# Wide stores of the split projections, another order of the prologue, and late maximum units in pairs

## What was changed

1. **Stores.** The scratch is (4 units, 12 slots, 128 rows, 256 tokens). The columns of the projections are packed so that the row is (column, head of the pair, pair). A part is stored over all 128 partitions at once: high twice (q, k; three copies each), mid twice (two copies each), low once for q and k together. Five DMAs in place of twelve. The loads are three as before; those of `QT` now write every second partition from rows 4 KB long that stand 8 KB apart.
2. **Prologue.** SP's order is another; `load(0)` and `load(1)` stand between the stores, the wait for `m_row[0]` is gone. The two value slots are filled by ACT (two instructions each, by way of the semaphore v_made) and no more by DVE; DVE does `normalise(4)` and `normalise(5)` ahead of `rest_make(2)`, `rest_make(3)`. ACT does `ox_copy(4)` ahead of `high_copy(3)`. PE's second `turn_over` is 4 matmuls in place of 8 and stands behind `qk_project(4)`.
3. **Late pairs.** Where beats 0 and 1, or 6 and 7, of a local iteration hold one late maximum unit each, both are done behind the second beat: both masks, then both sets of scores. That holds for 10 pairs (one in iterations 0 and 1 each, two in 2 to 5).
4. **Value products.** In local iterations PV_A stands behind beat 7 (6 before), and at beat 1 PV_B comes ahead of the projection of unit i+5 on PE and ACT.

```diff
-Q_SLOTS = ((0, 1, 2), (3, 4), (5,))
-K_SLOTS = ((1, 3, 5), (0, 4), (2,))
-STORED = 64
+TWICE, LOW_AT = (((0, 3, 1), (8, 11, 1)), ((4, 6, 1), (7, 12, 4))), (3, 7, 3)
+STORED = (32, 32, 16)
 class Local:
-    QK, PV_B, OT, VM, OX, PV_A, Y = 1, 1, 3, 3, 5, 6, 7
+    QK, PV_B, OT, VM, OX, PV_A, Y = 1, 1, 3, 3, 5, 7, 7
-        parts = nc.dram_tensor("stack_parts", (4, 2, 2, 6, 64, S), BF16, kind="Internal").ap()
+        parts = nc.dram_tensor("stack_parts", (4, 12, P, S), BF16, kind="Internal").ap()
...
+                def max_late_pair(n):
+                    for m in (n, n + 1):
+                        max_open(m)
+                        max_late_mask(m)
+                    for m in (n, n + 1):
+                        max_late_scores(m).then_inc(m_ps, 1)
...
+                def late_pair(i, k):
+                    if is_cross(i) or k not in (0, 6):
+                        return False
+                    ns = list(max_range(i, k)) + list(max_range(i, k + 1))
+                    return len(ns) == 2 and ns[1] < 8 * B and ns[0] % 8 in (4, 6)
+                def beat(i, k):
+                    scores(i, k)
+                    if late_pair(i, k):
+                        return
+                    if k > 0 and late_pair(i, k - 1):
+                        max_late_pair(max_range(i, k - 1)[0])
+                        return
                     for m in max_range(i, k):
                         max_unit_mms(m)
...
                 pe.wait_ge(xT_sb, 4)
-                turn_over(8)
                 x_turn(5, bank(7)).then_inc(xT_ps, 1)
                 qk_project(4, bank(5))
+                pe.wait_ge(xT_sb, 6)
+                turn_over(4)
...
+                def v_slot(e):
+                    act.wait_ge(s_ws, 1)
+                    nc.scalar.activation(V[:, e].rearrange("p a m c -> p (a m c)"), ones[:, 0:1].to_broadcast([P, 3 * PAIRS * 4 * VW]),
+                                         ACT.Copy, scale=0.0).then_inc(v_made, 1)
+                    act.wait_ge(v_made, 2 * e + 1)
+                    nc.scalar.copy(V[:, e, :, 0:4:3, HD], ones[:, 0:2 * 3 * PAIRS].rearrange("p (a m) -> p a m", m=2)).then_inc(v_made, 1)
                 high_copy(1, bank(1))
+                v_slot(0)
...
+                ox_copy(4, bank(6), S, 2 * S)
                 high_copy(3, bank(4))
-                ox_copy(4, bank(6), S, 2 * S)
                 ox_copy(5, bank(7), S, 2 * S)
                 raw_copy(4, bank(5))
+                v_slot(1)
...
-                link(nc.vector.memset(V[:, 0], 0.0))
-                link(nc.vector.memset(V[:, 0, :, 0:4:3, HD:HD + 1], 1.0))
+                link(nc.vector.memset(bias3[:], 0.0))
+                link(nc.vector.memset(onesb[:], 1.0))
+                normalise(4)
+                normalise(5)
                 rest_make(2, bank(3))
                 rest_make(3, bank(4))
...
-                    for j in range(2):
-                        for n, slots in enumerate((Q_SLOTS[part], K_SLOTS[part])):
-                            step = slots[1] - slots[0] if len(slots) > 1 else 1
-                            sp.dma_start(parts[u % 4, n, j, slots[0]:slots[-1] + 1:step].rearrange("s p t -> p s t"),
-                                         src[64 * j:64 * j + 64, n, u % 2 * S:(u % 2 + 1) * S].unsqueeze(1).to_broadcast(
-                                             [64, len(slots), S])).then_inc(part_out[part][u % 2], 16)
+                    if part < 2:
+                        for n, (lo, hi, step) in enumerate(TWICE[part]):
+                            sp.dma_start(kept[lo:hi:step].rearrange("s p t -> p s t"),
+                                         t[:, n].unsqueeze(1).to_broadcast([P, 3 - part, S])).then_inc(part_out[part][u % 2], 16)
+                    else:
+                        lo, hi, step = LOW_AT
+                        sp.dma_start(kept[lo:hi:step].rearrange("s p t -> p s t"), t).then_inc(part_out[2][u % 2], 16)
...
-                        sp.dma_start(QT[48 * j:48 * j + 48, u % SLOTS, j].rearrange("p r t -> p (r t)"),
-                                     parts[u % 4, 0, j].rearrange("s (c r) t -> (s c) (r t)", r=PAIRS)).then_inc(st_in[u % SLOTS], 16)
+                        sp.dma_start(QT[j:ROWS:2, u % SLOTS, j].rearrange("p r t -> p (r t)"),
+                                     kept[0:6].rearrange("s (c j r) t -> (s c) j (r t)", j=2, r=PAIRS)[:, j]
+                                     ).then_inc(st_in[u % SLOTS], 16)
...
                 store(1, 0)
+                store(1, 1)
                 load(0)
-                store(1, 1)
                 store(1, 2)
+                store(2, 0)
+                load(1)
                 query_row(2)
-                store(2, 0)
                 store(2, 1)
-                load(1)
+                store(3, 0)
                 store(2, 2)
-                for part in range(3):
-                    store(3, part)
+                store(3, 1)
+                load(2)
+                store(3, 2)
                 query_row(3)
-                sp.wait_ge(m_row[0], 16)
-                load(2)
                 load(3)
```

More of the change, by code:

```diff
@@ L258, in max_open, with max_late_mask, max_late_scores @@
                         pe.wait_ge(m_max, n - 2)
+                def max_late_mask(n):
+                    o = bank(3 + n % 3)
+                    nc.tensor.matmul(o.rearrange("p (x s) -> p x s", s=P)[:, :, W:P], identb[:],
+                                     tri_q[:].unsqueeze(1).to_broadcast([P, 4, W]),
+                                     start=True, stop=False, skip_group_check=True)
+                def max_late_scores(n):
+                    u, k = max_unit(n)
+                    o, s = bank(3 + n % 3), u % SLOTS
+                    r = slice(0, ROWS + 1)
+                    for x in range(4):
+                        pr, j = 2 * (k - 4) + x // 2, x % 2
+                        for cc in range(2):
+                            k0 = W * (1 + cc)
+                            last = nc.tensor.matmul(o[W * cc:W * cc + W, x * P:(x + 1) * P],
+                                                    QT[r, s, j, pr, k0 + W:k0 + 2 * W],
+                                                    KT[r, s, pr, k0:k0 + P],
+                                                    start=False, stop=(x == 3), skip_group_check=True)
+                    return last
                 def max_unit_mms(n):
@@ L278, in max_unit_mms, with scores @@
                     else:
[L279 to L293 removed]
+                        max_late_mask(n)
+                        last = max_late_scores(n)
+                    last.then_inc(m_ps, 1)
+                def max_late_pair(n):
[4 more added lines that the diff above has]
+                        max_late_scores(m).then_inc(m_ps, 1)
+                def scores(i, k):
                     n = before(i) + k
@@ L439, in iteration @@
                         beat(i, k)
-                        if k == at.QK and made is not None:
+                        if at is Cross and k == at.QK and made is not None:
                             if i >= 2:
@@ L445, in iteration @@
                             pv(i - 1, 1, bank(BX))
+                        if at is Local and k == at.QK and made is not None:
+                            if i >= 2:
+                                pe.wait_ge(y_done, i - 1)
+                            qk_project(made, bank(BY))
                         if k == at.OT and i >= 1:
@@ L526, in _ @@
                     max_unit_mms(n)
-                pe.wait_ge(s_dc, V_ALL)
+                pe.wait_ge(s_dc, CONST_ALL)
                 pe.wait_ge(v_sb, 1)
@@ L581, in v_copy @@
                     if u < 2:
-                        act.wait_ge(s_dc, (V_READY, V_ALL)[u])
+                        act.wait_ge(v_made, 2 * (u + 1))
                     else:
@@ L653, in iteration @@
                             o_copy(i - 1, bank(BX))
+                        if at is Local and k == at.QK and made is not None:
+                            raw_copy(made, bank(BY))
                         if k == at.VM and i + 1 < UNITS:
@@ L1187, in store @@
                 def store(u, part):
[L1188 to L1195 removed]
+                    sp.wait_ge((high_done, mid_done, low_done)[part], u + 1)
@@ new lines, in store @@
+                    t = (high, mid, low)[part][:, :, u % 2 * S:(u % 2 + 1) * S]
+                    kept = parts[u % 4]
+                    if part < 2:
[5 more added lines that the diff above has]
+                        sp.dma_start(kept[lo:hi:step].rearrange("s p t -> p s t"), t).then_inc(part_out[2][u % 2], 16)
@@ L1270, in _arrays @@
     f = {k: _np.asarray(v) for k, v in inputs.items()}
-    order = _np.array([(2 * pr + j) * HD + c for j in range(2) for c in range(HD) for pr in range(PAIRS)])
+    order = _np.array([(2 * pr + j) * HD + c for c in range(HD) for j in range(2) for pr in range(PAIRS)])
     wqkv = f["L0_attn_w_qkv"]
```

37 lines of the change are left out of this document (9 added, 28 removed).

## What the kernel has to compute

```python
x = x + local_attention(layernorm(x))      # chunks of 64 queries over 128 keys, causal
x = x + cross_attention(layernorm(x), ctx) # 256 queries over 256 keys, masked, with biases
x = x + ffn(layernorm(x))                  # ternary weights, rows rounded to 8 bits, depthwise conv of 3 taps, silu
# attention: scores = q @ k.T / sqrt(8); softmax(scores) @ v; then an output projection
```

## Where the time went without the edit

| | before |
|---|---|
| time, median of 3 runs | 321.65 us (319.15 to 323.3) |
| the profiled execution | 319.63 us |
| its span | 317.9 us |
| PE busy | 283.1 us, 89% |
| DVE busy | 223.8 us, 70% |
| ACT busy | 165.2 us, 52% |
| POOL busy | 142.3 us, 45% |
| prologue up to iteration 1 | 0 to 58.6 us |
| local iterations 1 to 7 | 58.6 to about 150 us |

### Its profile

How to read it: one execution, slowest core, us unless ns; L and a number is a source line. 1 busy time by engine, 2 the same in 40 slices (tenths; PEclk the granted TensorE clock), 3 DMA queues, 4 the chain that set the end, 5 groups by cost and what they waited for, 6 DMA issues and landing times.

```text
span 317.9 us, 8708 instructions
## 1 busy us (share of the span) xinstructions
PE 283.1 (89%) x3310; PEld 181.0 (57%) x3315; DVE 223.8 (70%) x562; ACT 165.2 (52%) x329; POOL 142.3 (45%) x219
## 2 busy tenths in 40 slices
PE   6519295999999999999999999999988988999993
PEld 2405164777787777777566655556544454544541
DVE  7846271458667666988787778687775359999674
ACT  2311023454565565557776776677677762333432
POOL 7754397274685684674967530000026303442000
PEclk9978676899999999999999999999999999999999
DMA  5465649457584663554645645300000000000001
GB/s 172 87 153 121 165 94 255 117 114 211 176 237 119 194 158 91 143 136 93 161 108 129 168 92 144 107 3 3 1 2 1 2 1 2 26 17 18 22 22 33
DMA packets 36376, 30.98 MB, mean 97 GB/s; under 512 B 4812, under 2 KB 32364, under 8 KB 36208
## 3 DMA queue, kind: packets, MB, share of 16 engines
q1 hardware_dynamic: 35464, 30.00, 37.7%
q10 hardware_dynamic: 872, 0.44, 0.5%
HBM read 16.53 MB, written 13.63 MB: 95 GB/s over the span
## 4 chain that ended last, share of the span: by engine, by line
PE 65%; DVE 11%; SPq 11%; issue 4%; ACT 4%; DMA 3%; ACTq 1%; POOL 0%; DVEq 0%
SPq L1193 9%; PE ps L338 9%; PE ps L303 8%; PE ps L268 7%; PE ps L403 7%; PE ps L351 5%; PE ps L314 4%; PE ps L286 3%; PE ps L309 2%; PE ps L378 2%; ACT probs L598 2%; PE ps L362 2%; PE ps L272 2%; PE ps L276 2%; DVE probs L839 2%
## 5 line engine op out<-in xcount | busy, mean ns | idle before, releaser
L759 DVE TENSOR_REDUCE negm<-ps 128x2 bf16<-128x512 f32 (+1 forms) x192 | 123.7, 690 | 60.4 <-PE ps L276 27.1
L598 ACT ACTIVATE probs<-ps 128x512 f32<-128x512 f32 x192 | 105.8, 608 | 42.8 <-PE ps L314 30.3
L303 PE MATMUL ps<-QT,KT 98*128 98x512 bf16 x128 | 47.5, 382 | 4.3 <-ACT probs L598 4.1
L268 PE MATMUL ps<-KT,QT 97*128 97x256 bf16 x256 | 47.5, 272 | 0.5
L403 PE MATMUL ps<-tapw,xqT 128*128 128x512 f32 x96 | 44.1, 592 | 0.3 <-issue 0.2
L268 PEld LDWEIGHTS ps<-KT,QT 97*128 97x128 bf16 x256 | 23.8, 98 | 14.9 <-DVE negm L759 2.8
L338 PE MATMUL ps<-probs,V 128*32 128x256 f32 x512 | 30.9, 382 | 0.7 <-ACT probs L598 0.7
L1006 POOL TENSOR_TENSOR ve<-mv,eps 128x2 f32<-128x2 f32 x8 | 1.6, 197 | 64.0 <-DVE mv L796 64.0
L1061 POOL TENSOR_SCALAR_AFFINE_SELECT probs<-probs 128x512 f32<-128x512 f32 x32 | 21.2, 663 | 14.9 <-ACT probs L598 14.9
L636 ACT ACTIVATE probs<-ps 128x512 f32<-128x512 f32 x16 | 9.6, 598 | 33.2 <-PE ps L403 31.0
L403 PEld LDWEIGHTS ps<-tapw,xqT 128*128 128x128 f32 x96 | 18.2, 190 | 15.0 <-issue 14.3
(11 more groups left out here) (137 smaller groups left out, 503.4 us busy)
## 6 DMA issues: line engine op xcount, KB each, us to landing
stack_parts<-high SPq DMA_DIRECT2D x64, 96.0 KB
QT<-stack_parts SPq DMA_DIRECT2D x32, 192.0 KB
KT<-stack_parts SPq DMA_DIRECT2D x16, 384.0 KB
stack_parts<-mid SPq DMA_DIRECT2D x64, 64.0 KB, 2.3
stack_parts<-low SPq DMA_DIRECT2D x64, 32.0 KB, 1.9
CT<-in_ctx_t_dram SPq DMA_DIRECT2D x1, 1024.0 KB, 7.6
out_dram<-probs SPq DMA_DIRECT2D x16, 64.0 KB, 1.5
tapw<-in_taps_dram SPq DMA_DIRECT2D x1, 768.0 KB, 6.3
```

Source lines behind the costliest of these rows:

```text
L268: last = nc.tensor.matmul(o[:, j * S:(j + 1) * S], QT[r, s, j, pr, t * P:(t + 1) * P], KT[r, s, pr, :], start=True, stop=True)
L303: last = nc.tensor.matmul(o.rearrange("p (j q) -> p j q", j=2), KT[r, s, pr, kt * P:(kt + 1) * P], QT[r, s, :, pr, :], start=True, stop=True)
L598: nc.scalar.activation(probs[:, k, :], bank(n % 3), ACT.Exp, scale=SCALE).then_inc(s_exp, 1)
L759: nc.vector.tensor_reduce(dst, src, AX.X, ALU.max, negate=True).then_inc(m_max, 1)
```

## Expected

The prediction took SP's DMA issues to bound the prologue and PE the local iterations. 319.63 - 13.0 (stores and prologue) - 2.0 (pairs) = 304.6 us, 306.6 by the median; forecast 305.5, range 300.5 to 311.

## On the chip

New time over old: 0.952, so faster.

| | before | changed |
|---|---|---|
| median time, us | 321.29 (4 runs, 319.15 to 323.3) | 305.47 (4 runs, 304.28 to 308.15) |
| ratio to before, 95% | | 0.952 (0.943 to 0.961) |
| profiled execution, us | 319.63 | 308.15, the slowest of its four |
| its span, us | 317.9 | 306.4 |

The forecast was 305.5 us in a range of 300.5 to 311. Two later series of the same kernel gave 304.73 us, ratio 0.943 (0.932 to 0.953), and 305.56 us, ratio 0.951 (0.946 to 0.956). Medians are of all runs of a series; the ratios leave out a run more than 1.5% above the fastest of its kernel (one each in experiments 2, 5, 6 and 12, whose medians would fall by 0.7 to 1.0 us without it). Two more executions of the changed kernel were profiled, of 305.75 us ("the second profile") and of 308.19 us ("the third").

A forecast was written before the change was run, and what follows sets the result against it.

The forecast's parts named there:

- What bounds the kernel: Whole kernel: a prologue bound by SP issuing DMAs, about 0.65 us a store, then local iterations bound by PE.
- afterwards there is slack: After the prologue: unit 4's stack, wanted near 60 us, can be in place by 48.
- The walk: Prologue followed DMA by DMA at assumed prices: iteration 1 starts at 44.9 in place of 58.63, 13.7 us less.
- part 1: Stores and prologue: 28 issues fewer for units 0 to 3; gain 13.0 us, between 9 and 17.
- POOL comes late next: End of prologue: `low_part(4)` waits for store (2, 2), ends at 32.4; `keep(0, 3)` then ends at 43.8.
- Pairs and value products: Local iterations: 0.2 us for each of 10 pairs by fewer column-split changes, 2.0 us, bounds 0 and 3.4.
- the step on the value products: Local iterations: PV_A a beat later hides nothing new; PV_B ahead of the projection delays `raw` by 1 us, harmlessly.
- A: Prologue: DMA engines and landings bind harder, loads 2 us later each, maxima row after 6 us; 309.5 us, chance 0.2.
- B: Prologue: POOL never gates and wide stores make the DMA engines quicker, gaining 17 us; 301.5 us, chance 0.12.
- C: Local iterations: pairs save nothing, or DVE, served in bunches, gives it back; 307.5 us, chance 0.2.
- D: Each unit's loads: writing `QT` into every second partition is slow; 331 us at 10 us a load, chance 0.03.
- The sum: Whole time: 319.63 - 13.0 - 2.0 = 304.6 us, or 306.6 by the median; 305.5 taken between.

The follow-up runs named there:

- experiment 2: The kernel before with the wide stores and loads alone, all else as before: 309.53 us, ratio 0.959.
- experiment 5: The changed kernel without late pairs, value products at their new places: 304.94 us, ratio 0.949.
- experiment 6: The changed kernel run again unaltered: 304.73 us.
- experiment 12: The changed kernel run again unaltered, beside the others of its call: 305.56 us.
- experiment 1: The changed kernel with narrow stores again, four DMAs of 64 partitions each, 12 a unit, into the new scratch: 325.17 us, ratio 1.0095.
- experiment 7: The changed kernel with POOL's zero slots made while it waits and the mask row behind iteration 1: 303.79 us, ratio 0.944.
- experiment 3: The changed kernel without late pairs and with the value products where they were before: 309.07 us, ratio 0.960.
- experiment 9: The changed kernel with POOL's list shortened and the taps' load issued behind unit 13's stack: 304.46 us, ratio 0.947.
- experiment 10: The changed kernel with only the context and its weights issued early, behind the query rows: 306.1 us, ratio 0.953.
- experiment 11: The changed kernel with POOL's list shortened, the taps' load late and the context and its weights issued early: 302.4 us, ratio 0.944.

## Afterwards

### Why the prediction was right

**What bounds the kernel.** Right, and shown: wide stores alone give 12 of the 16 us, and undoing them alone costs 20, not all of which is their own (experiment 1). SP's issues held the kernel, but not only in the prologue, as the step said. The statement that afterwards there is slack holds for the changed kernel and not for narrow stores in the new order, where the context came 6.75 us late.

**The walk.** Its marks against the profile, in brackets without the 1.4 us of the slow projections: maximum unit 0 21.6, measured 23.18 (21.8); unit 8 27.5, 29.05 (27.7); iteration 0 32.2, 32.21 (30.8); `low_part(4)` ends 32.4, 32.37 (31.0); iteration 1 44.9, 45.75 (44.4), each forecast first. The gain of part 1 was put at 13.0 and measures 12.9, 12.9 and 15.1 in the three profiles. That the first fits so well is in part luck, of errors that cancel. Four prices were too high: a store issue costs 0.46 us and not 0.65; a load issue 0.58; the DMA engines move 216/0.76 = 284 GB/s when busy from 13 to 33 us and not 202 and 240; and units 8 to 13 take 32.21 - 29.05 = 3.2 us and not 4.7. Against them stand the 1.4 us of slow projections and the value products of iteration 0, which take 1.94 us at the half clock and not 1.1. The landing of (2, 2) that POOL waits for was walked to 31.2 and came at 26.79 + 4.28 = 31.07, without the slow projections 29.7:

```profile
13.00:33.00 20.00, 16.01 (x136) 10.73 (x136) 16.68 (x37) 7.87 (x15) 14.59 (x17) 0.91 0.76 216
45.00:48.00 3.00, 3.00 (x53) 1.86 (x46) 0.39 (x1) 0.60 (x1) 1.09 (x2) 0.53 0.30 96
```

**POOL comes late next.** Right in this profile: 1.91 us for x of unit 6 and 0.61 us for `keep(0, 3)`, which ends 11.4 us behind `low_part(4)`, as forecast. Experiment 7 shows it by taking POOL's list away: iteration 1 then starts at 41.01. Two things were missing. PE falls to the half clock behind these waits (0.53 granted from 45 to 48 us), so iteration 1 lasts 13.95 us against 13.42. And in the second profile the row of maxima was late ahead of iteration 0, took 4.6 us to land, and POOL then waited 2.14 us for DVE's statistics, which stand behind iteration 0's first maxima: both chains end within a microsecond or two of each other.

**Pairs and value products.** 2.0 us forecast. Undisturbed iterations 2 to 5 are 4 x 0.57 = 2.3 us shorter; the new places cost 0.2 in iteration 6 and about 0.5 behind it, together more than the 0.5 that I had as a limit. The term for a pair was right in size and reason: 0.2 us forecast, (12.30 - 11.96)/2 = 0.17 with the old places, where the pair of beats 6 and 7 takes the late unit away from in front of PV_A, and (12.19 - 11.73)/2 = 0.23 with the new. What failed is the step on the value products, which I put at nothing. They save 0.11 us for each change of split that they spare. And "`keep` had long been done" is wrong: the earlier trace rows are of iteration 2, in which the mask ended at 81.95,

```profile
81.29 0.66 POOL L1061 TENSOR_SCALAR_AFFINE_SELECT probs<-probs 128x512 f32<-128x512 f32 x1
```

and the 0.46 us from the late scores to the value products hold 0.12 us of waiting for it; in iterations 3 to 5 it is 0.34, as before a full-width matmul. In iteration 0 the later place hides more of it, as experiments 3 and 5 show. The idle of L286 fell less than the gain:

```profile
L271 PEld LDWEIGHTS ps<-KT,QT 97*64 97x64 bf16 x256 | 7.9, 111 | 4.0 <-issue 3.1
```

3.1 us against 4.3 in the earlier trace rows, 0.12 us for each of 10 pairs; the return carries the rest. The formula of the page "TensorE: Matmul & The Clock Gate" of the Trainium skill, "Back-to-back issue gap", by which order changes nothing, does not describe this: the four orders of the same matmuls differ by up to 0.57 us an iteration here. That section of the Trainium skill gives its formula for a matmul by itself, and about 81 ns each for a stream of weight loads and matmuls of 128 columns, so the prediction's "only columns and a fixed cost" leaves a part of it out; that figure has no term for the order either.

**The rivals.** A (309.5, landings and the row) did not decide but is there: its mechanism, the small row behind large transfers, shows in 10 of the 13 profiles taken besides that of before, as waits of 0.26 to 1.74 us at the head of an iteration. B's price was not reached, but its doubt was wrong: I saw no cheaper byte, and the DMA engines needed 102.6 us for what took 0.377 x 317.9 = 119.8 us. The page "DMA: Bandwidth & Descriptors" of the Trainium skill, "Rules for kernel authors", has that under 64 KB a transfer is mostly overhead. The trace agrees in the direction: 14% less engine time for the same bytes, in 1792 packets fewer, all of them under 512 B, 16 for each of the 112 DMAs saved; that overhead was most of a narrow store no run shows. C is out in the iterations, where two pairs by themselves save 0.34 us, and can't be told from the forecast in the whole time. D is out: of its price only a dearer issue of the loads shows, 0.58 us in place of 0.42.

**The sum.** In the profiled executions 11.5 us, where 15.0 were forecast: 12.9 from the prologue; then 0.5 lost in iteration 1, 0.1 + 0.6 - 1.35 + 0.6 - 0.2 = -0.3 in iterations 2 to 6, and 0.6 behind. The medians give 15.8 us. The gap is in the disturbances, which differ between executions of one kernel (spans of 302.5 to 306.4 us in the first series), and in the 1.4 us of slow projections. The agreement of 305.47 with 305.5 is closer than the method is.

**The stalls called issue.** The page names nothing that PE waits for there, but the traces list the packets of every DMA queue, and one queue carries instructions: 26 packets of 16 KB in each profile. In nine profiles PE has one such stall of over 0.3 us, of 0.31 to 2.87 us, and each time one of these packets had ended 1.27 to 1.54 us before PE went on. In the changed kernel it runs from 85.12 to 86.08 us and the stall ends at 87.50; in the third profile from 83.67 to 84.63 and 85.94. It is the eighth such packet. In the five other profiles with the same order of PE's work (the second one and experiments 7, 9, 10 and 11), which have no stall in iteration 4, it starts 0.35 to 0.90 us before that iteration; in these two it starts 1.4 and 2.7 us behind the iteration's start. So PE, by this timing, waits for its next instructions, and the packet that brings them comes late. The five stalls of over 1 us come behind stretches with a DMA share of 0.95 to 1.07 (0.96 to 1.05 from 80 to 86 us in the changed kernel); that the bulk transfers hold it up fits, and was not tried apart.

What stays open besides: what the pairs gain in whole time, and whether the new prologue order is worth anything; both are below what these runs resolve. So is why the new places of the value products gain more in whole time than their iterations show.

### What to carry to other kernels

Count the DMAs that one queue must issue before the compute can start, and look beyond the stage where the queue is seen on the chain: merging them moved everything behind them too, and saved transfer time besides. When transfers get denser, look for the small one that gates the next step; it stands behind whatever bulk was issued before it. Moving one bulk load alone only uncovered the next here, and no such move showed a gain beyond the intervals. Count the changes of column split and order matmuls so that there are few: here each was worth 0.11 to 0.12 us. And ask of work that waits for another engine whether something ready can go ahead of it. A wait of 0.1 to 0.2 us is marked nowhere in the timeline; it shows only as a longer distance between two starts, so compare several iterations before calling one undisturbed.

### What the hardware did that I had not expected

- In the quiet prologue a store from 128 partitions costs SP's queue 0.45 to 0.49 us, one from 64 partitions 0.63 to 0.67, with one, two or three copies. At a high DMA share single ones take more (2.05 us for two at 27.72 in the changed kernel).
- A change of the array's column split cost 0.11 to 0.12 us of PE, in four orders of the same matmuls.
- A stall of PE with no releaser ended 1.27 to 1.54 us behind the end of a 16 KB instruction packet, nine times out of nine.
- Every DMA of this kind brought 16 packets under 512 B besides its data. (119.8 - 102.6) us x 16 engines / 1792 packets is 0.15 us of an engine for each, an estimate which lays all the difference to them.
- An 8 KB transfer took up to 6.6 us to land beside bulk loads (before, and experiment 7), against a median of 2.3 in the changed kernel.
- The first projections of the changed kernel's profile ran at half speed (1.19 and 1.22 us) while the granted clock was recorded as 1.00 from 6 to 13 us; the durations are the better witness there.
